# Router weights of token blocks 1 to 3: other steps for their transposes and copies, another queue for their stores

## The chip, the cores and the metric

The kernel runs on one core of a Trainium2 chip. The core has four engines that compute: TensorE (PE; its weight loads are shown apart as PEld), VectorE (DVE), ScalarE (ACT) and GpSimd (POOL). SyncE (SP) issues most DMA transfers. Each engine works through its own list of instructions in order, and the engines wait for each other on semaphores. The metric is device time of one launch in microseconds, lower is better.

## The reference

A block of a transformer in "macaron" form over 2048 tokens of 128 features: half a mixture-of-experts FFN, an attention with 16 heads, and the same FFN again.

```python
x = x + 0.5 * _L0_ffn_ref(_layernorm(x), router_w, router_b, w1, b1, w2, b2)
x = x + _L0_attn_ref(_layernorm(x), wq, wk, wv, wo_w, wo_b)
x = x + 0.5 * _L0_ffn_ref(_layernorm(x), router_w, router_b, w1, b1, w2, b2)

def _L0_ffn_ref(...):
    logits = hidden_states @ router_w + router_b            # 16 experts
    topw, topi = top_k(softmax(logits), 4); topw /= sum(topw)
    c = sum(one_hot(topi) * topw)                           # 2048 x 16, zero off the top 4
    for e in range(16):                                     # dense: every expert sees every token
        out += (gelu(x @ w1[e] + b1[e]) @ w2[e] + b2[e]) * c[:, e]
```

## The kernel before, in words

The program has three phases: the first FFN (names that begin with f1_), the attention (at_), and the second FFN (f2_); the profile writes f_ for both FFNs. `ffn_phase` is called twice, with `first` true and then false.

**An FFN.** The 2048 tokens are 4 blocks of 512 (`NB`, `BLK`). A unit is one half of one expert for one block: 16 experts times 2 halves are 32 units a block (`UNITS`), 128 units an FFN. A unit takes these steps:

- TensorE, `mids` (L703): three matmuls into a bank of `mid`. The fp32 product is made of a high and a low part of the weights and of the activations: w1h by hh, w1h by hl, w1l by hh.
- ScalarE, `gelu` (L390), into `g`.
- VectorE, `gate` (L558): g times the router weight of that expert, spread over all partitions, into `gc`. The spread weight comes from a bank of `cb` for units 0 to 9 of block 0, where TensorE makes it (`spread`, L710), and for all others from `c_all` in SBUF.
- ScalarE (L405): the high part `gh` of gc. VectorE (L569): the low part `gl`, which is gc less gh.
- TensorE (L769): three matmuls that add w2h by gh, w2h by gl and w2l by gh to `acc`. This text calls them the down matmuls.

Step u of TensorE issues `mids` of unit u+3, then the down matmuls of unit u (`LEAD` is 3). Step u of ScalarE is `gelu` of u+1, then `gh` of u. Step u of VectorE is `gate` of u+1, then `gl` of u. `blocks_loop` writes steps 0 to 9 of block 0 out in full (`TURN` is 10); the rest is a hardware loop over three turns and a tail. So a step cannot go ahead of its place: what stands in a list behind a waiting instruction waits too.

**The router weights.** VectorE ranks the logits, and forms `c2`, in token order (L505 to L532). Of each block of it TensorE makes four 128x128 transposes into the bank `aux` (`transpose_weights`, L724). ScalarE copies that bank twice: all of it to `c2T` (L395), which feeds the spreads and the bias matmuls (L763), and 16 rows of it to `cT` (L398, shown as hT), which goes to DRAM (`c_scratch`, L247, on SyncE's queue). From there SyncE loads a row, spread over 128 partitions, for each expert from the fifth on (L268). There is one bank `aux`, so the transposes of block b wait until both copies of block b-1 are made (L721, L722). Before the change the transposes of blocks 1, 2 and 3 stand in steps 0, 1 and 2 of TensorE, and both copies of a block in the same steps of ScalarE (L407 to L409).

**GpSimd in the first FFN.** It makes five of the eight low parts of the weights by itself, each 128x1024 (`split_low`, L300), for two of these the high part as well (L298). The last two of the five, quarter 3 of w1l and of w2l, are first read by the matmuls of units 24 and on.

**The second FFN's start.** The routing is in two parts: blocks 0 to 2, and block 3, whose logits stand in bank 3 of `mid`, which `mids` of unit 3 writes over. TensorE waits for both parts ahead of step 0 (L752); VectorE makes the last of block 3's c2 (`weigh(1)`) behind `gate(0, 0)` (L600 to L602).

Of the kernel before, what the change touches and what calls it, by code (L numbers as in the profile page):

```python
# [15 lines left out]
ALU = mybir.AluOpType  # L16
# [7 lines left out]
BLK = 512  # L24
# [102 lines left out]
def ffn_phase(nc, nm, dram, consts, x_tok, st, mv, rstd, ln, hT, stage, weights, c_scratch, first, ahead=None, scratch=None):  # L127
# [4 lines left out]
    with ExitStack() as ctx:  # L132
# [62 lines left out]
        if not first:  # L195
            s_out, s_out_last = sem("out"), sem("out_last")
            s_at, s_rd, s_o = sem("acc_transposed"), sem("rden"), sem("o")
            s_ot, s_oc, s_pr = sem("oT"), sem("oT_copied"), sem("projected")
# [11 lines left out]
        s_yt, s_xn = sem("y_transposed"), sem("x_new")  # L210
        s_lt, s_ltc, s_init = sem("logits_T"), sem("logits_T_copied"), sem("init")
# [3 lines left out]
        UNREAD = 8  # L215
        AT_END = 3
# [13 lines left out]
        def _(sp):  # L230
# [14 lines left out]
            for b in range(NB):  # L245
                sp.wait_ge(s_cT, b + 1)
                sp.dma_start(c_scratch[b], cT[:, b * BLK:(b + 1) * BLK]).then_inc(s_c_stored, 16)  # L247
            sp.wait_ge(s_c_stored, 16 * NB)
            sp.sem_inc(s_c_all[0], 16)
# [10 lines left out]
            def step(b, u):  # L260
# [3 lines left out]
                if u % HALVES or by_tensor_engine(b, u):  # L264
                    return
                sp.wait_ge(s_gc, b * UNITS + u - 6)
# [9 lines left out]
        def _(pool):  # L276
            if first:
# [6 lines left out]
                nc.gpsimd.tensor_copy(identr[:], ident[:]).then_inc(s_tables, 1)  # L284
            if not first:
                for b in range(NB - 1):
                    store(pool, b, s_out)
                pool.wait_ge(s_out, 16 * (NB - 1))
            if first:
# [15 lines left out]
                pool.wait_ge(s_c2, 1)  # L305
# [4 lines left out]
        def _(act):  # L310
# [89 lines left out]
            def step(b, u):  # L400
# [5 lines left out]
                if isinstance(b, int) and b == 0:  # L406
                    if u + 1 < NB:  # L407
                        copy_c2T(u + 1)
                        copy_cT(u + 1)  # L409
                    if u == TURN - 1:  # L410
                        act.wait_ge(s_c_stored, 16 * NB)
                elif u == 1:
                    copy_acc(b - 1)
# [21 lines left out]
        def _(dve):  # L435
# [64 lines left out]
            def rank(part):  # L500
# [5 lines left out]
                ch.link(nc.vector.tensor_tensor(eq[:, ts, :], LOGIT[part][:, ts, :], thr, ALU.is_equal))  # L506
# [107 lines left out]
        def _(pe):  # L614
# [134 lines left out]
            def step(b, u):  # L749
                last = isinstance(b, int) and b == NB - 1  # L750
                if isinstance(b, int) and (b, u) == (0, 0):
                    pe.wait_ge(s_c2, len(PARTS))  # L752
# [5 lines left out]
                if isinstance(b, int) and b == 0 and u + 1 < NB:  # L758
                    transpose_weights(u + 1)
# [12 lines left out]
                if u == 3:  # L772
                    if isinstance(b, int) and b == 0:
                        pe.wait_ge(s_c2T, NB)
                    else:
                        transpose_y(b - 1)
# [762 lines left out]
```

## Time and profile before

| | us |
|---|---|
| median of 3 runs | 1117.12 (1114.64 to 1117.29) |
| the profiled execution | 1116.16 |
| its span, first to last instruction | 1114.2 |
| busy TensorE / VectorE / ScalarE / GpSimd | 1080.0 / 1004.5 / 927.2 / 49.2 |
| first FFN | about 0 to 231 |
| second FFN | about 899 to 1114 |

The times in rows are microseconds from the span's start. The duration of a matmul is that of one whose neighbours overlap it: a new one of 512 columns starts about every 0.23 us. The bracket at the end of a row is the idle time of that engine before it, and what ended it.

### The profile page before, as it was taken

How to read it: one execution, taken by the hardware profiler on the slowest of the kernel's cores; microseconds unless marked ns; L12 is line 12 of the kernel's file. 1: busy time of each engine (PE TensorE's matmuls, PEld its weight loads, DVE VectorE, ACT ScalarE, POOL GpSimd, SP SyncE). 2: the span in 40 equal slices, each digit the busy share in tenths (PEclk: the TensorE clock that was granted, in tenths of full speed). 3: DMA queues.
4: the chain of work that ended last, by engine and by line, in shares of the span. 5: the costliest groups of instructions: out<-in, count | busy, mean ns of one | idle time of the engine just before them, and what ended most of it. 6: DMA issues, size and time to landing. Idle time of an engine off the chain costs nothing. (4 is left out here: it accounts for less than half of the span.)

```text
span 1114.2 us, 23027 instructions
## 1 busy us (share of the span) xinstructions
PE 1080.0 (97%) x8302; PEld 598.5 (54%) x8302; DVE 1004.5 (90%) x1408; ACT 927.2 (83%) x1664; POOL 49.2 (4%) x37
## 2 busy tenths in 40 slices
PE   8899999999999999999999999999999979999998
PEld 4587777855444344443434443444334447787876
DVE  6699898989999999999999999999995477898987
ACT  5788888842699999999999999999999767888886
POOL 5200000025100000000000000000000000000000
PEclk9999999999999999999999999999999999999999
DMA  8133322467100000000000000000000002233231
GB/s 216 39 92 93 92 87 85 142 210 256 39 12 1 11 11 11 1 11 11 11 1 11 11 11 1 12 11 1 1 2 1 1 2 64 93 103 95 94 99 53
DMA packets 38046, 58.51 MB, mean 53 GB/s; under 512 B 3808, under 2 KB 13152, under 8 KB 37920
## 3 DMA queue, kind: packets, MB, share of 16 engines
q1 hardware_dynamic: 37040, 56.05, 16.5%
q8 instruction: 59, 0.97, 0.4%
q0 software_dynamic: 240, 0.79, 0.2%
q10 hardware_dynamic: 672, 0.42, 0.1%
q14 instruction: 35, 0.29, 0.1%
HBM read 49.64 MB, written 9.70 MB: 53 GB/s over the span
## 5 line engine op out<-in xcount | busy, mean ns | idle before, releaser
L1121 DVE TENSOR_REDUCE at_mpart<-at_ring_ps 128x2 f32<-128x1024 f32 x512 | 582.5, 1217 | 6.6 <-PE at_ring_ps L1275 5.0
L1105 ACT ACTIVATE stage<-at_st_ps 128x512 f32<-128x512 f32 x1024 | 546.4, 597 | 42.0 <-PE at_st_ps L1299 25.6
L1299 PE MATMUL at_st_ps<-qm,kr 32*128 32x512 f32 x1024 | 323.7, 495 | 0.0
L1309 PE MATMUL at_acc_ps<-stage,at_v 128*9 128x256 f32 x4096 | 316.7, 381 | 6.4 <-ACT at_acc_s L1039 6.4
L1299 PEld LDWEIGHTS at_st_ps<-qm,kr 32*128 32x128 f32 x1024 | 159.0, 181 | 209.6 <-ACT stage L1105 145.9
L1275 PE MATMUL at_ring_ps<-kr,qm 32*128 32x512 f32 x1024 | 255.4, 495 | 1.6 <-DVE at_mpart L1121 1.6
L390 ACT ACTIVATE f_g<-f_mid_ps,b 128x512 f32<-128x512 f32 x256 | 177.0, 692 | 57.3 <-PE f_mid_ps L703 57.1
L558 DVE TENSOR_TENSOR f_gc<-f_g,f_c_all 128x512 f32<-128x512 f32 x236 | 163.3, 692 | 30.5 <-ACT f_g L390 15.2
L569 DVE TENSOR_TENSOR f_gl<-f_gc,f_gh 128x512 fp32r<-128x512 f32 x256 | 176.7, 690 | 0.3
L405 ACT CAST f_gh<-f_gc 128x512 fp32r<-128x512 f32 x256 | 156.4, 611 | 1.3 <-DVE f_gc L558 1.3
L1309 PEld LDWEIGHTS at_acc_ps<-stage,at_v 128*9 128x9 f32 x4096 | 61.3, 88 | 132.5 <-issue 70.9
L769 PE MATMUL f_acc_ps<-f_gh,w2h 128*128 128x512 f32 x256 | 103.6, 405 | 6.0 <-DVE f_gl L569 6.0
L703 PE MATMUL f_mid_ps<-f_hh,w1h 128*128 (+1 forms) x256 | 102.4, 400 | 1.5 <-DVE c L532 1.5
L1275 PEld LDWEIGHTS at_ring_ps<-kr,qm 32*128 32x128 f32 x1024 | 94.2, 181 | 14.2 <-DVE at_mpart L1121 9.6
L769 PE MATMUL f_acc_ps<-f_gl,w2h 128*128 128x512 f32 x256 | 101.8, 397 | 0.0
L703 PE MATMUL f_mid_ps<-f_hl,w1h 128*128 (+1 forms) x256 | 101.6, 397 | 0.0
L769 PE MATMUL f_acc_ps<-f_gh,w2l 128*128 128x512 f32 x256 | 101.6, 397 | 0.0
L703 PE MATMUL f_mid_ps<-f_hh,w1l 128*128 (+1 forms) x256 | 100.7, 393 | 0.0
L769 PEld LDWEIGHTS f_acc_ps<-f_gh,w2h 128*128 128x128 f32 x256 | 48.2, 188 | 22.6 <-DVE f_gl L569 11.7
L703 PEld LDWEIGHTS f_mid_ps<-f_hh,w1h 128*128 128x128 f32 x256 | 48.3, 189 | 14.4 <-DVE c L532 2.1
L769 PEld LDWEIGHTS f_acc_ps<-f_gh,w2l 128*128 128x128 f32 x256 | 48.2, 188 | 11.8
L703 PEld LDWEIGHTS f_mid_ps<-f_hh,w1l 128*128 128x128 f32 x256 | 48.3, 189 | 11.7
(195 smaller groups left out, 583.5 us busy)
## 6 DMA issues: line engine op xcount, KB each, us to landing
f_c_all<-c_scratch SPq DMA_DIRECT2D x118, 256.0 KB, 3.1
stage<-in_w SPq DMA_DIRECT2D x8, 512.0 KB, 8.2
kr<-k_scratch SPq DMA_DIRECT2D x16, 256.0 KB, 4.0
qm<-q_scratch SPq DMA_DIRECT2D x16, 256.0 KB, 2.6
stage<-in_rope SPq DMA_DIRECT2D x4, 512.0 KB, 7.9
k_scratch<-stage SPq DMA_DIRECT2D x6, 256.0 KB, 3.0
q_scratch<-at_by_gpsimd_hi SPq DMA_DIRECT2D x6, 256.0 KB, 2.5
x_tok<-in_x SPq DMA_DIRECT2D x4, 256.0 KB, 6.1
```

Of the source, the lines that this page charges most:

```text
L390: nc.scalar.activation(g[:, u % 2, :], mid[:, u % 4, :], ACT.Gelu, bias=b1[:, u % UNITS:u % UNITS + 1]).then_inc(s_gelu, 1)
L405: nc.scalar.copy(gh[:, u % 4, :], gc[:, u % 4, :]).then_inc(s_ghi, 1)
L558: nc.vector.tensor_tensor(gc[:, u % 4, :], g[:, u % 2, :], spread_c, ALU.mult).then_inc(s_gc, 1)
L569: nc.vector.tensor_tensor(gl[:, u % 4, :], gc[:, u % 4, :], f32(gh[:, u % 4, :]), ALU.subtract).then_inc(s_glo, 1)
L703: mm = nc.tensor.matmul(mid[:, u % 4, :], wp[:, w], hp[:, ts], start=(n == 0), stop=(n == 2))
L769: mm = nc.tensor.matmul(acc[:], wp[:, w], gp[:, u % 4, :], start=False, stop=(u == UNITS - 1 and n == 2))
L1105: nc.scalar.activation(probs[:, 2 * (T % DEEP) + head // 2, head % 2 * BLK:(head % 2 + 1) * BLK], st_ps[:, n % SCORES, :], ACT.Exp, scale= ...
L1121: nc.vector.tensor_reduce(part[:, 2 * pair:2 * pair + 2, t, c], ring[:, bank], AX_X, ALU.max).then_inc(s_red, 1)
L1275: mm = nc.tensor.matmul(ring[:, bank, n, :], qm[g][rows, t * P:(t + 1) * P], kr[rows, g, c * BLK:(c + 1) * BLK], start=True, stop=True)
L1299: nc.tensor.matmul(st_ps[:, n % SCORES, :], kr[rows, g, s * P:(s + 1) * P], qm[g][rows, :], start=True, stop=True).then_inc(s_st, 1)
L1309: mm = nc.tensor.matmul(acc[QUAD * h:QUAD * h + VW, at:at + HALF], v[:, s, g * HG + h, :], probs[:, 2 * ((G * STEPS + s) % DEEP) + h // 2, ...
```

## The change

- ScalarE's copies of block 1, 2 and 3 to c2T stand in steps 2, 5 and 8, those to cT in steps 3, 6 and 9 (`SPREAD_COPY`). TensorE's transposes of these blocks stand in steps 1, 4 and 7 (`TRANSPOSE_AT`).
- SyncE stores block 0 alone, and its store itself raises the semaphore that a bare increment raised before. GpSimd's queue stores blocks 1 to 3. SyncE waits for these stores at unit 0 of blocks 1 to 3, ScalarE ahead of its first overwriting of that place.
- In the first FFN GpSimd's list has the three stores ahead of its last two low parts, where a wait for c2 was.
- The comparison with the threshold raises a semaphore of its own. Ahead of step 0 TensorE waits for that (both parts), not for c2 of both parts. c2 of block 3 is waited for at its transposes in step 7.

```diff
-            for b in range(NB):
-                sp.wait_ge(s_cT, b + 1)
-                sp.dma_start(c_scratch[b], cT[:, b * BLK:(b + 1) * BLK]).then_inc(s_c_stored, 16)
-            sp.wait_ge(s_c_stored, 16 * NB)
-            sp.sem_inc(s_c_all[0], 16)
+            sp.wait_ge(s_cT, 1)
+            sp.dma_start(c_scratch[0], cT[:, 0:BLK]).then_inc(s_c_all[0], 16)
+            sp.wait_ge(s_c_all[0], 16)
...
+                if u == 0:
+                    sp.wait_ge(s_c_stored, 16 * (NB - 1))
...
+            def store_weights():
+                for b in range(1, NB):
+                    pool.wait_ge(s_cT, b + 1)
+                    pool.dma_start(c_scratch[b], cT[:, b * BLK:(b + 1) * BLK]).then_inc(s_c_stored, 16)
+
             if not first:
+                store_weights()
...
-                pool.wait_ge(s_c2, 1)
+                store_weights()
                 for c, m in AFTER_ROUTING:
                     split_low(c, m)
...
+        TRANSPOSE_AT, SPREAD_COPY = (1, 4, 7), (2, 5, 8)
...
                 if isinstance(b, int) and b == 0:
-                    if u + 1 < NB:
-                        copy_c2T(u + 1)
-                        copy_cT(u + 1)
-                    if u == TURN - 1:
-                        act.wait_ge(s_c_stored, 16 * NB)
+                    if u in SPREAD_COPY:
+                        copy_c2T(SPREAD_COPY.index(u) + 1)
+                    if u - 1 in SPREAD_COPY:
+                        copy_cT(SPREAD_COPY.index(u - 1) + 1)
                 elif u == 1:
+                    act.wait_ge(s_c_stored, 16 * (NB - 1))
                     copy_acc(b - 1)
...
-                ch.link(nc.vector.tensor_tensor(eq[:, ts, :], LOGIT[part][:, ts, :], thr, ALU.is_equal))
+                nc.vector.tensor_tensor(eq[:, ts, :], LOGIT[part][:, ts, :], thr, ALU.is_equal).then_inc(s_compared, 1)
+                dve.wait_ge(s_compared, part + 1)
...
                 if isinstance(b, int) and (b, u) == (0, 0):
-                    pe.wait_ge(s_c2, len(PARTS))
+                    pe.wait_ge(s_compared, len(PARTS))
...
-                if isinstance(b, int) and b == 0 and u + 1 < NB:
-                    transpose_weights(u + 1)
+                if isinstance(b, int) and b == 0 and u in TRANSPOSE_AT:
+                    transpose_weights(TRANSPOSE_AT.index(u) + 1)
```

How the lists read. TensorE, first FFN, step 0 before (L703 is `mids` of unit 3, L724 the transposes, L763 the bias, L769 the down matmuls):

```order
L703 MATMUL f1_mid_ps<-f1_hh,w1h 128x512 [waits f1_small_lo,f1_c2]
L703 MATMUL f1_mid_ps<-f1_hl,w1h 128x512
L703 MATMUL f1_mid_ps<-f1_hh,w1l 128x512
L724 MATMUL f1_aux_ps<-ident,c2 128x128 [waits f1_cT,f1_c2T,f1_c2]
L724 MATMUL f1_aux_ps<-ident,c2 128x128 x3
L763 MATMUL f1_acc_ps<-f1_c2T,b2h 128x512 [waits f1_acc_copied]
L763 MATMUL f1_acc_ps<-f1_c2T,b2l 128x512
L769 MATMUL f1_acc_ps<-f1_gh,w2h 128x512 [waits f1_weights_lo_by_pool,f1_gl]
```

The same place after the change (line numbers are nine higher), and on to the transposes of block 1 in step 1:

```order
L712 MATMUL f1_mid_ps<-f1_hh,w1h 128x512 [waits f1_small_lo,f1_compared_with_threshold]
L712 MATMUL f1_mid_ps<-f1_hl,w1h 128x512
L712 MATMUL f1_mid_ps<-f1_hh,w1l 128x512
L772 MATMUL f1_acc_ps<-f1_c2T,b2h 128x512 [waits f1_acc_copied]
L772 MATMUL f1_acc_ps<-f1_c2T,b2l 128x512
L778 MATMUL f1_acc_ps<-f1_gh,w2h 128x512 [waits f1_weights_lo_by_pool,f1_gl]
L778 MATMUL f1_acc_ps<-f1_gl,w2h 128x512
L778 MATMUL f1_acc_ps<-f1_gh,w2l 128x512
L712 MATMUL f1_mid_ps<-f1_hh,w1h 128x512 [waits f1_gelu]
```

The transposes are gone from step 0 and the bias follows `mids` directly. The wait ahead of `mids` of unit 3 names the comparison and not c2.

ScalarE, first FFN, steps 0 to 2 before (L405 is `gh`, L395 and L398 the two copies, L390 `gelu`):

```order
L405 CAST f1_gh<-f1_gc 128x512 [waits f1_down,f1_gc]
L395 CAST f1_c2T<-f1_aux_ps 128x512 [waits f1_c2_transposed]
L398 COPY hT<-f1_aux_ps 16x512
L390 ACTIVATE f1_g<-f1_mid_ps,b1 128x512 [waits f1_mid]
L405 CAST f1_gh<-f1_gc 128x512 [waits f1_down,f1_gc]
L395 CAST f1_c2T<-f1_aux_ps 128x512 [waits f1_c2_transposed]
L398 COPY hT<-f1_aux_ps 16x512
```

ScalarE, first FFN, steps 0 to 3 after the change (L413 is `gh`, L403 and L406 the copies, L398 `gelu`):

```order
L413 CAST f1_gh<-f1_gc 128x512 [waits f1_down,f1_gc]
L398 ACTIVATE f1_g<-f1_mid_ps,b1 128x512 [waits f1_mid]
L413 CAST f1_gh<-f1_gc 128x512 [waits f1_down,f1_gc]
L398 ACTIVATE f1_g<-f1_mid_ps,b1 128x512 [waits f1_mid]
L413 CAST f1_gh<-f1_gc 128x512 [waits f1_down,f1_gc]
L403 CAST f1_c2T<-f1_aux_ps 128x512 [waits f1_c2_transposed]
L398 ACTIVATE f1_g<-f1_mid_ps,b1 128x512 [waits f1_mid]
L413 CAST f1_gh<-f1_gc 128x512 [waits f1_down,f1_gc]
L406 COPY hT<-f1_aux_ps 16x512
```

A step has at most one copy behind its `gh`; two of three steps had both before, and the first copy has moved from step 0 to step 2.

GpSimd, first FFN, from its third low part on, before (stage holds the weights as loaded):

```order
L300 TENSOR_TENSOR w1l<-stage,w1h 128x1024 [waits f1_hi_by_pool]
L298 CAST w1h<-stage 128x1024 [waits f1_w1_3,f1_c2]
L300 TENSOR_TENSOR w1l<-stage,w1h 128x1024 [waits f1_hi_by_pool]
L298 CAST w2h<-stage 128x1024 [waits f1_w2_3]
L300 TENSOR_TENSOR w2l<-stage,w2h 128x1024 [waits f1_hi_by_pool]
```

And after the change:

```order
L308 TENSOR_TENSOR w1l<-stage,w1h 128x1024 [waits f1_hi_by_pool]
L290 DMA c_scratch<-hT 16x512 [waits f1_cT] x3
L306 CAST w1h<-stage 128x1024 [waits f1_w1_3]
L308 TENSOR_TENSOR w1l<-stage,w1h 128x1024 [waits f1_hi_by_pool]
L306 CAST w2h<-stage 128x1024 [waits f1_w2_3]
L308 TENSOR_TENSOR w2l<-stage,w2h 128x1024 [waits f1_hi_by_pool]
```

The four operations now stand behind three stores, of which the last waits for ScalarE's copy in step 9.

## Rows read from the trace of the kernel before

**Rows 1.** The page: busy time, share of the span, instructions of each engine.

```profile
PE 1080.0 (97%) x8302; PEld 598.5 (54%) x8302; DVE 1004.5 (90%) x1408; ACT 927.2 (83%) x1664; POOL 49.2 (4%) x37
```

**Rows 2.** The instructions in order of time, first FFN, two steady units.

```profile
60.15 0.69 DVE L558 TENSOR_TENSOR f_gc<-f_g,f_c_all 128x512 f32<-128x512 f32 x1
60.53 0.40 PE L769 MATMUL f_acc_ps<-f_gh,w2h 128*128 128x512 f32 x1
60.73 0.69 ACT L390 ACTIVATE f_g<-f_mid_ps,b 128x512 f32<-128x512 f32 x1 [0.20 <-PE f_mid_ps L703]
60.76 0.68 DVE L569 TENSOR_TENSOR f_gl<-f_gc,f_gh 128x512 fp32r<-128x512 f32 x1
...
61.93 0.40 PE L769 MATMUL f_acc_ps<-f_gh,w2h 128*128 128x512 f32 x1
```

**Rows 3.** The same view, first FFN, steps 0 to 3: TensorE where it waits.

```profile
39.62 0.50 PE L769 MATMUL f_acc_ps<-f_gh,w2h 128*128 128x512 f32 x1 [1.64 <-DVE f_gl L569]
...
41.36 0.60 PE L724 MATMUL f_aux_ps<-ident,c 128*128 128x128 f32 x4
...
41.71 0.48 PE L769 MATMUL f_acc_ps<-f_gh,w2h 128*128 128x512 f32 x1
...
45.27 0.50 PE L769 MATMUL f_acc_ps<-f_gh,w2h 128*128 128x512 f32 x1 [1.32 <-DVE f_gl L569]
...
47.58 0.51 PE L769 MATMUL f_acc_ps<-f_gh,w2h 128*128 128x512 f32 x1 [0.41 <-DVE f_gl L569]
```

**Rows 4.** The same view, first FFN, steps 0 and 2: the other three engines.

```profile
36.64 2.38 POOL L300 TENSOR_TENSOR w2l<-stage,w2h 128x1024 fp32r<-128x1024 f32 x1
...
37.57 0.59 ACT L395 CAST f_c2T<-f_aux_ps 128x512 fp32r<-128x512 f32 x1
37.57 1.99 DVE L569 TENSOR_TENSOR f_gl<-f_gc,f_gh 128x512 fp32r<-128x512 f32 x1
...
38.18 0.58 ACT L398 COPY hT<-f_aux_ps 16x512 f32<-16x512 f32 x1
...
41.99 0.59 ACT L395 CAST f_c2T<-f_aux_ps 128x512 fp32r<-128x512 f32 x1 [2.01 <-PE f_aux_ps L724]
```

**Rows 5.** GpSimd's instructions in order of time, end of the first FFN's routing.

```profile
32.09 1.04 POOL L298 CAST w1h<-stage 128x1024 fp32r<-128x1024 f32 x1 [4.75 <-DVE c L532]
...
35.52 1.04 POOL L298 CAST w2h<-stage 128x1024 fp32r<-128x1024 f32 x1
```

**Rows 6.** The instructions in order of time, second FFN, its start.

```profile
915.37 0.21 DVE L506 TENSOR_TENSOR f_eq<-f_mid_ps,f_top 128x64 f32<-128x64 f32 x1
...
915.38 0.66 PE L724 MATMUL f_aux_ps<-ident,c 128*128 128x128 f32 x4 [1.59 <-DVE c L532]
...
916.71 0.96 PE L710 MATMUL f_cb_ps<-f_c2T,onehot 128*128 128x512 f32 x2
...
919.14 0.79 PE L703 MATMUL f_mid_ps<-f_hh,w1h 128*128 128x512 f32 x1 [1.46 <-DVE c L532]
...
919.60 0.68 DVE L569 TENSOR_TENSOR f_gl<-f_gc,f_gh 128x512 fp32r<-128x512 f32 x1
...
922.29 0.63 PE L769 MATMUL f_acc_ps<-f_gh,w2h 128*128 128x512 f32 x1
922.72 0.63 PE L769 MATMUL f_acc_ps<-f_gl,w2h 128*128 128x512 f32 x1
...
930.86 0.50 PE L769 MATMUL f_acc_ps<-f_gh,w2h 128*128 128x512 f32 x1 [0.42 <-DVE f_gl L569]
```

**Rows 7.** Busy time by stretch: length, each engine's busy us, granted clock, DMA share, GB/s.

```profile
917.00:918.00 1.00, 0.68 (x2) 0.01 (x1) 0.69 (x4) 0.83 (x2) 0.00 (x0) 0.52 0.00 0
...
923.00:924.00 1.00, 1.00 (x4) 0.76 (x4) 0.39 (x1) 1.00 (x2) 0.00 (x0) 0.57 0.13 29
```

**Rows 8.** The instructions in order of time, second FFN, a store from GpSimd's queue.

```profile
980.27 0.92 POOL L222 DMA_DIRECT2D out<-x_tok  x1 [696.28 <-DVE x_tok L587]
...
980.51 0.69 DVE L569 TENSOR_TENSOR f_gl<-f_gc,f_gh 128x512 fp32r<-128x512 f32 x1
```

More of the change, by code:

```diff
@@ L196, in ffn_phase @@
             s_out, s_out_last = sem("out"), sem("out_last")
-            s_at, s_rd, s_o = sem("acc_transposed"), sem("rden"), sem("o")
+            s_at, s_o = sem("acc_transposed"), sem("o")
             s_ot, s_oc, s_pr = sem("oT"), sem("oT_copied"), sem("projected")
@@ L210, in ffn_phase @@
         s_yt, s_xn = sem("y_transposed"), sem("x_new")
+        s_compared = sem("compared_with_threshold")
         s_lt, s_ltc, s_init = sem("logits_T"), sem("logits_T_copied"), sem("init")
@@ L771, in step @@
                 mm.then_inc(s_down, 1)
[L772 to L776, printed above, removed]
+                if u == 3 and not (isinstance(b, int) and b == 0):
+                    transpose_y(b - 1)
             def transpose_y(b):
```

## The prediction

> **What bounds the kernel now.** I read the page's busy times first, then TensorE's waits in the two stretches that the change touches (steps 0 to 9 of each FFN), then all engines there in order of time, and the granted clock. TensorE is busy 97% of the span and VectorE 90% [rows 1]. In a steady stretch of an FFN the down matmuls of two units begin at 60.53 and 61.93 [rows 2]: 1.40 us a unit, six matmuls at about 0.23, without a gap. TensorE sets this pace. VectorE is close behind: gate and gl start 0.61 apart when they follow each other (60.15, 60.76), so it needs 1.22 of the 1.40. The gl that starts at 60.76 ends at 61.44, and its down matmuls begin at 61.93. So VectorE's lead over TensorE is 0.49 us, and it can win back 0.18 a unit.
>
> At the start of the first FFN's units TensorE waits three times for gl: 1.64 before 39.62, 1.32 before 45.27, 0.41 before 47.58 [rows 3]. The reader is to see two causes in the rows of the other engines [rows 4]. The first gl takes 1.99 instead of 0.68: it starts at 37.57, while GpSimd's subtraction runs from 36.64 to 39.02, and ends 0.54 after it. The later ones come from ScalarE: in each of steps 0 to 2 it makes both copies of aux (37.57 and 38.18, 0.6 each) before the next gelu, and waits 2.01 us for the transposes ahead of the copy at 41.99.
>
> In the second FFN TensorE waits 1.59 us until 915.38 for the first c2 and 1.46 until 919.14 for the last [rows 6]. From 917 on its granted clock is half, 1.2 instead of 2.4 GHz, and it is full again shortly before 924 [rows 7]; the clock fell behind the first of these waits. At half clock a matmul starts every 0.43 (922.29, 922.72) [rows 6].
>
> **Part 1: transposes and copies spread, first FFN.** The same number of matmuls and copies runs; only waits can go. Without the copies, ScalarE can take gelu and gh one after the other, and GpSimd has nothing to do at 37.57, so gl of unit 0 takes 0.68 and ends at 38.26. The down matmuls of unit 0 begin about 0.05 later (as 39.62 follows 39.56), at 38.3. From there to the down matmuls of unit 3 TensorE has three units (4.20), two spreads (0.23 each, as any matmul of 512) and one block's transposes (0.35, from 41.36 to the next matmul at 41.71 [rows 3]): 5.0, so they begin at 43.3 instead of 47.58. Two blocks' transposes are still to come, 0.6. Gain 47.58 - 43.3 - 0.6 = 3.7.
>
> Is something else late then? ScalarE idles 0.20 a unit in the steady stretch [rows 2], and as the end of one instruction lies beside the start of the next, it can spare about 0.3. Two copies in three steps are 1.2 against 0.9, and the lead pays the rest: laid out step by step, gl of units 3 to 9 ends 0.1 to 0.4 before TensorE wants it. I cost it at nothing; if it fails, it is 0.3 a block, 0.9 for three.
>
> **Part 2: the same and the new wait, second FFN.** The comparison of block 3 ends at 915.58, so mids of unit 3 follows the two spreads of 916.71, at 917.2, and not at 919.14 [rows 6]. But gl of unit 0 stays where it is: VectorE makes the last c2 ahead of gate 1 and gl 0 (919.60 to 920.28) [rows 6]. So TensorE waits there instead, and the down matmuls of unit 0 begin at 920.3 and not at 922.29. I let the clock be half until 923.9, as before: down 1.29, mids 1.29, spread 0.43, transposes 0.65 bring it to 924.0. Then at full clock down, mids, down, mids and a spread, 4 x 0.70 + 0.24: the down matmuls of unit 3 begin at 927.0 and not at 930.86. Less the 0.6 still to come: gain 3.3.
>
> **Part 3: GpSimd's four operations move into the loop.** This is the price. Before, they ran from 32.09 to 39.02 [rows 4, 5], mostly while VectorE had nothing to do, and cost the long gl. After, they stand behind the third store, which waits for ScalarE's copy in step 9. By the walk of part 1 that copy ends at about 52.2, and the store takes GpSimd up to 0.92 [rows 8]: they begin near 53. There gate reads c_all, so from now on both of VectorE's operations of a unit read two tensors in SBUF, as the long gl did (gates that read cb in PSUM did not grow). Their length is twice a conversion of 1.04 and a subtraction of 2.38, 6.84, with 0.08 between the two (35.52 + 1.04, 36.64) [rows 4, 5].
>
> What a hold costs: VectorE stands still for it, less the lead. One lead of 0.49 is spent, and 0.18 a unit is won back over some five units, 0.9: 6.84 - 0.49 - 0.9 = 5.4. From below: if the four come well apart and the lead and the idle 0.18 are there each time, 6.84 - 4 x 0.67 = 4.2; if VectorE lets GpSimd in only where it would be idle and TensorE feels none of it, 0. From above: 6.8, with the lead already spent on the copies. Below zero there is nothing, since no work goes. I take 5.4, near the one row that shows a hold (1.99 - 0.68 = 1.31 of VectorE's time lost for 1.45 of overlap). The four are not late themselves: w1l's quarter is first wanted in step 21, some 12 units or 17 us after 53.
>
> The Trainium skill has a rule for this (SBUF — State Buffer, Who interferes with whom): a VectorE instruction with two SBUF inputs and a GpSimd instruction that reads SBUF exclude each other for the whole instruction, whichever starts first. The trace agrees, with 1.99 us for that gl. By this rule part 3 costs nearly its full length; by a rule of shared bandwidth it would be a fraction of it.
>
> **Part 4: stores and waits.** Three stores of 16x512 go from SyncE's queue to GpSimd's in each FFN. A gl that ran beside such a queue entry kept its 0.69 [rows 8], so I charge nothing to VectorE. SyncE is free earlier; VectorE did not wait for c_all before. The added waits (SyncE's at unit 0, ScalarE's ahead of its copy of acc) come some 30 us after the last store: 0. Behind SyncE's stand the loads of c_all, behind ScalarE's the copy of acc and so the gelus, so a late store would show at once.
>
> **The sum.** -3.7 - 3.3 + 5.4 = -1.6 us against the profiled execution, 1116.16 (span 1114.2 and 1.96 around it): 1114.6. The median shown is 0.96 above the profiled execution; against it I forecast 1117.12 - 1.6 = 1115.5.
>
> **The rivals.**
> - *The holds cost nothing.* GpSimd works in VectorE's idle time or beside it. For it: VectorE has 0.18 idle a unit. Against it: the long gl. Time: 1117.12 - 7.0 = 1110.1.
> - *The clock does not fall in the second FFN.* TensorE waits less before 919, though now before 920.3. At full clock the walk of part 2 gives 925.3 instead of 927.0: 1.7 more, 1113.8.
> - *The clock falls in the first FFN too.* The holds make TensorE stand 5.4 us out of some 14, and before, a wait of 1.59 us stands 1.6 us ahead of the fall at 917. But 1.64 and 1.32 us at 39 and 45 brought none. If it falls for as long as in the second FFN, 6.9 us, it costs up to half: +3.4, 1118.9.
> - *GpSimd gets no turn (the slower side).* If VectorE's operations follow one another so closely that GpSimd is kept out from step 9 to step 21, TensorE stands at mids of unit 24. Then VectorE empties its three units (3.7), GpSimd makes quarter 3 of w1l (3.5), and the next two operations hold VectorE while TensorE lives on its three steps (about 1.9 left): 9.1 in place of 5.4, and the clock falls, 3.4. -7.0 + 9.1 + 3.4 = +5.5, 1122.6. It decides from the point at which GpSimd has not ended its second operation by step 21. Against it: VectorE idles in every unit.
>
> **Chances.** The forecast 0.52, its own range 1113.5 to 1117.5; holds free 0.12; no fall in the second FFN 0.13; a fall in the first 0.15; GpSimd kept out 0.08. Within 0.3%, 3.4 us, a measurement of this kernel can't tell a change. Faster than 1113.8: the free holds, half of the third case and the forecast's edge, 0.26. Slower than 1120.5: the last case and an edge of the fourth, 0.10. Same: 0.64. For the range I leave out the free holds and the kept-out case: 1111.5 to 1119.8.
>
> **What would show it.** Part 1: the first gl at 0.7, the down matmuls of unit 3 near 43.3, no wait for gl in steps 1 to 8. Part 2: mids of unit 3 near 917 relative to its start, a wait for gl before the down matmuls of unit 0. Part 3: GpSimd's four operations near 53 to 62, gates and gls of 1.5 to 4 us beside them, and TensorE waits for gl that sum to about 5. Part 3 is wrong if VectorE's operations there stay at 0.69, or if TensorE waits under 3 us; the forecast is wrong if GpSimd ends after 70, or if the clock shows half in the first FFN.

## The result and the profile after

| | before | after |
|---|---|---|
| median of 20 runs, us | 1115.47 (1114.64 to 1117.33) | 1120.44 (1116.31 to 1123.96) |
| ratio after / before, 95% interval | | 1.0032 [1.0022, 1.0041] |
| the profiled execution, its span | 1116.16, 1114.2 | 1116.31, 1114.4 |

The change made the kernel slightly slower, and the measured 1120.44 us lies outside the predicted range (1111.5 to 1119.8, with 1115.5 as the forecast). The ratio is near that of the runs' means (1.0031); that of the two medians is 1.0045, since the median of after lies in its slowest group of runs. Two later series of the same kernel gave 1.0010 and 1.0029. The profiled execution of after is its fastest run and looks like no change at all: the median lies 4 us above it. Most of what follows is about these 4 us. This text calls it a fall where TensorE's granted clock drops from full (2.4 GHz) to half (1.2 GHz), and a hold where VectorE or GpSimd is kept waiting by an instruction of the other. In all, 42 runs of the changed kernel were timed. They lie in three groups: 18 near 1116.5, 9 near 1118.1 and 15 near 1120.8, at mean granted clocks of 0.996 to 0.998, 0.994 to 0.996 and 0.992 to 0.995, mostly. Their common median is 1117.9, and which group is the middle one decides the median of a series. The kernel before shows a mean clock of 1.000 in 15 of the last 23 runs (median of these 1115.1); the changed one in none.

The page of after, its busy times, beside [rows 1]: TensorE is at 1079.2 and 1080.0 before, VectorE has 3.7 us more.

```profile
PE 1079.2 (97%) x8302; PEld 598.1 (54%) x8302; DVE 1008.2 (90%) x1408; ACT 925.9 (83%) x1664; POOL 53.3 (5%) x43
```

TensorE in order of time, after, first FFN (the duration is the second column, idle time stands in brackets), which answers to [rows 3]:

```profile
36.49 0.73 PE L719 MATMUL f_cb_ps<-f_c2T,onehot 128*128 128x512 f32 x2 [1.13 <-ACT f_c2T L403]
39.21 0.50 PE L778 MATMUL f_acc_ps<-f_gh,w2h 128*128 128x512 f32 x1 [0.82 <-DVE f_gl L578]
...
44.42 0.40 PE L778 MATMUL f_acc_ps<-f_gh,w2h 128*128 128x512 f32 x1
...
58.80 0.80 PE L778 MATMUL f_acc_ps<-f_gh,w2h 128*128 128x512 f32 x1 [3.24 <-DVE f_gl L578]
59.40 0.63 PE L778 MATMUL f_acc_ps<-f_gl,w2h 128*128 128x512 f32 x1
59.82 0.63 PE L778 MATMUL f_acc_ps<-f_gh,w2l 128*128 128x512 f32 x1
...
63.01 0.50 PE L778 MATMUL f_acc_ps<-f_gh,w2h 128*128 128x512 f32 x1 [1.28 <-DVE f_gl L578]
```

The waits of 1.32 and 0.41 of [rows 3] are gone, the first is 0.82 in place of 1.64, and no wait stands between 39.21 and the loop's entry near 55. In their place there is one of 3.24 and one of 1.28 us, where GpSimd's four operations now run. Behind the first, matmuls follow each other at 0.42 (59.40, 59.82) and not at 0.23: the clock falls inside that wait, at about 58.6, and is full again at 62.0. GpSimd and then VectorE there, after (VectorE's first row is the gl that took 1.99 in [rows 4]):

```profile
53.91 0.48 POOL L290 DMA_DIRECT2D c_scratch<-hT  x1 [4.35 <-ACT hT L406]
54.39 1.05 POOL L306 CAST w1h<-stage 128x1024 fp32r<-128x1024 f32 x1
55.52 2.67 POOL L308 TENSOR_TENSOR w1l<-stage,w1h 128x1024 fp32r<-128x1024 f32 x1
58.15 1.49 POOL L306 CAST w2h<-stage 128x1024 fp32r<-128x1024 f32 x1
59.72 2.69 POOL L308 TENSOR_TENSOR w2l<-stage,w2h 128x1024 fp32r<-128x1024 f32 x1
```

```profile
38.46 0.69 DVE L578 TENSOR_TENSOR f_gl<-f_gc,f_gh 128x512 fp32r<-128x512 f32 x1
...
54.59 1.40 DVE L567 TENSOR_TENSOR f_gc<-f_g,f_c_all 128x512 f32<-128x512 f32 x1 [0.76 <-ACT f_g L398]
55.92 2.83 DVE L578 TENSOR_TENSOR f_gl<-f_gc,f_gh 128x512 fp32r<-128x512 f32 x1
58.67 1.52 DVE L567 TENSOR_TENSOR f_gc<-f_g,f_c_all 128x512 f32<-128x512 f32 x1
60.11 2.84 DVE L578 TENSOR_TENSOR f_gl<-f_gc,f_gh 128x512 fp32r<-128x512 f32 x1
62.88 0.68 DVE L567 TENSOR_TENSOR f_gc<-f_g,f_c_all 128x512 f32<-128x512 f32 x1
```

Each of VectorE's operations ends some 0.5 us after one of GpSimd's: the two engines take strict turns, one instruction each, and three of GpSimd's own operations grow too (2.67, 1.49 and 2.69 against 2.38 and 1.04 in [rows 4, 5]; the first conversion keeps its 1.05).

The second FFN of after, which answers to [rows 6]. The clock is full here, 1.00 in both stretches of [rows 7]:

```profile
919.40 0.66 PE L733 MATMUL f_aux_ps<-ident,c 128*128 128x128 f32 x4 [1.62 <-DVE c L541]
...
920.73 0.73 PE L719 MATMUL f_cb_ps<-f_c2T,onehot 128*128 128x512 f32 x2
921.30 0.40 PE L712 MATMUL f_mid_ps<-f_hh,w1h 128*128 128x512 f32 x1
...
924.37 0.51 PE L778 MATMUL f_acc_ps<-f_gh,w2h 128*128 128x512 f32 x1 [1.74 <-DVE f_gl L578]
...
929.57 0.40 PE L778 MATMUL f_acc_ps<-f_gh,w2h 128*128 128x512 f32 x1
```

**A ledger.** To compare kernels piece by piece I read three lengths from each trace: P, the start of the first spread (35.60 before, 36.49 after); A, from there to the down matmuls of unit 15 in the first FFN; B, the same in the second. In all traces but those of e_pieces and after_look3 the span is P + A + B + 1018.2 to within 0.1, so there all that the edits do lies in A and B.

| kernel | P | A | B | half clock in A | span |
|---|---|---|---|---|---|
| before | 35.60 | 29.13 | 31.29 | none | 1114.2 |
| after, as profiled | 36.49 | 32.22 | 27.45 | 3.4 us | 1114.4 |
| e_early | 36.66 | 29.40 | 27.46 | 3.4 us | 1111.7 |
| e_late | 35.59 | 34.89 | 29.72 | 6.8 us | 1118.4 |
| e_memset | 36.19 | 26.57 | 27.46 | none | 1108.5 |
| e_pieces | 36.24 | 29.80 | 27.44 | none | 1114.4 |
| e_cut_steps | 36.62 | 26.63 | 27.21 | none | 1108.7 |

P is 35.6 to 36.8 in all traces but one. It is the length of the warm-up's 24 matmuls at the very start, 12.05 to 13.25, and some 23.5 more, so it follows the warm-up; no part of the change stands there. Only e_bunched has 38.69, with a warm-up of 13.52 and the clock at half for 3.4 us from 25.8 on, in the routing.

### The profile page after: what moved, and what is told of

Its sections match the earlier page's. It is cut to its first block and busy times, and to the rows that moved or that the text cites. A ratio compares the mean times of both kernels' runs of the same rounds, so it can differ in the third digit from the quotient of the medians.

```text
span 1114.4 us, 23022 instructions
## 1 busy us (share of the span) xinstructions
PE 1079.2 (97%) x8302; PEld 598.1 (54%) x8302; DVE 1008.2 (90%) x1408; ACT 925.9 (83%) x1664; POOL 53.3 (5%) x43
## 5 line engine op out<-in xcount | busy, mean ns | idle before, releaser
L398 ACT ACTIVATE f_g<-f_mid_ps,b 128x512 f32<-128x512 f32 x256 | 176.6, 690 | 55.4 <-PE f_mid_ps L712 55.2
L578 DVE TENSOR_TENSOR f_gl<-f_gc,f_gh 128x512 fp32r<-128x512 f32 x256 | 179.7, 702 | 0.3
L413 ACT CAST f_gh<-f_gc 128x512 fp32r<-128x512 f32 x256 | 156.5, 611 | 6.0 <-DVE f_gc L567 6.0
```

Of the source, the lines that this page charges most:

```text
L398: nc.scalar.activation(g[:, u % 2, :], mid[:, u % 4, :], ACT.Gelu, bias=b1[:, u % UNITS:u % UNITS + 1]).then_inc(s_gelu, 1)
L413: nc.scalar.copy(gh[:, u % 4, :], gc[:, u % 4, :]).then_inc(s_ghi, 1)
L578: nc.vector.tensor_tensor(gl[:, u % 4, :], gc[:, u % 4, :], f32(gh[:, u % 4, :]), ALU.subtract).then_inc(s_glo, 1)
```

## The experiments

Each run's number is the median of its series, with the ratio to the kernel before run beside it (its median was 1115.2 to 1115.7). Line numbers of an experiment can be some higher than those of after.

**e_early: the four operations back ahead of the loop.**

```diff
-                store_weights()
+                pool.wait_ge(s_c2, 1)
                 for c, m in AFTER_ROUTING:
                     split_low(c, m)
+                store_weights()
```

> The changed kernel with GpSimd's last two low parts put back ahead of the three stores, behind the wait for c2, as before the change. Everything else of the change stays. Theory A (the four GpSimd operations in the loop hold VectorE: 4.5 us of TensorE waits, and the clock falls after them): these waits vanish, the clock stays full in the first FFN after 40, the first gl takes about 2 us again; time 1110 to 1112, ratio to before 0.995 to 0.997. Theory B (spreading the copies or the stores from GpSimd's queue costs the time, the low parts do not): 1116 to 1120, no better than the changed kernel.

Measured: 1113.57 (1112.93 to 1113.83), ratio 0.9975 [0.9965, 0.9985]: faster than both kernels. The rest of the change is a gain, and the move of the four operations is the loss. VectorE and TensorE in e_early in order of time, and then its windows of 1 us, where the granted clock is the third number from the end:

```profile
38.63 1.99 DVE L579 TENSOR_TENSOR f_gl<-f_gc,f_gh 128x512 fp32r<-128x512 f32 x1
...
40.68 0.50 PE L779 MATMUL f_acc_ps<-f_gh,w2h 128*128 128x512 f32 x1 [2.12 <-DVE f_gl L579]
```

```profile
41.00:42.00 1.00, 1.00 (x6) 0.81 (x5) 1.00 (x3) 0.62 (x1) 0.00 (x0) 0.96 0.00 0
42.00:43.00 1.00, 1.00 (x4) 0.70 (x3) 1.00 (x2) 0.00 (x0) 0.00 (x0) 0.50 0.00 0
```

The down matmuls of unit 0 begin 4.02 after the first spread, as before, and yet the clock falls at about 41.9 where before it stayed full. Before, four transposes stood in that gap and the wait was 1.64; with them moved away it is 2.12.

**e_late: the kernel before, with only the four operations moved to the first steps of the loop.**

```diff
-                pool.wait_ge(s_c2, 1)
+                pool.wait_ge(s_gc, TURN + 1)
```

> The kernel before with one edit: GpSimd's last two low parts wait for gate of unit 10 (step 9) and not for c2. No copy, transpose or store moves. Theory A: gate and gl of units 10 to 13 take 1.4 to 2.8 us, TensorE waits 4 to 6 us there and the clock falls in at least some runs; less 1.3 for the first gl, 3 to 5 us slower than before, with more to it where the clock stays low: ratio 1.003 to 1.008. Theory B: no difference from before, 0.999 to 1.001.

Measured: 1120.92 (1119.55 to 1124.72), ratio 1.0054 [1.0039, 1.0068]. One of its six runs had a mean clock of 1.000: 1119.55. Against such runs of before in that series (1115.4) it is 4.2 slower, after a gain of 1.3 from the first gl, which is short here too: 5.5 us is the price of the holds alone, from that one run. The others lie 1 to 5 us higher, at clocks of 0.994 to 0.997. Its trace, of one of these others, shows waits of 2.12 and 2.54 and 6.8 us at half clock behind the first.

**e_memset: the four operations only write.** High and low part of the last four experts' weights are filled with zeros instead of made, so their product is missing; GpSimd is as long at work (8 us), and these fills read nothing.

```diff
-                    split_low(c, m)
...
+                    for part in (hi, dst, dst):
+                        last = nc.gpsimd.memset(f32(part[:, s]), 0.0)
...
+                    nc.gpsimd.memset(f32(dst[:, s]), 0.0).then_inc(s_wlo, 1)
```

> The changed kernel, but in place of the last two conversions and subtractions GpSimd writes zeros over the same four places, 8 fills of 128x1024 of about 0.9 us one after the other, at the same point behind the third store. So w1 and w2 of the last four experts are left out. The fills keep GpSimd busy for about 7 us, as the four operations did, but read nothing. Theory A1 (VectorE and GpSimd exclude each other where both read SBUF by a shared way): gates and gls beside the fills stay at 0.69, TensorE does not wait, the clock does not fall at 58: 1111 to 1112.5. Theory A2 (any GpSimd operation on SBUF holds VectorE): gates and gls of 1.3 to 1.6 us, 4 us or more of waits, 1116 to 1118. Theory C (SBUF bandwidth is shared, by bytes): longer by a part, 0.8 to 1.0 each.

Measured: 1111.38 (1110.75 to 1112.48), ratio 0.9965 [0.9952, 0.9978]. GpSimd's fills run to 62.05, and VectorE beside them keeps its length:

```profile
55.14 1.97 POOL L320 MEMSET w1l<- 128x1024 f32 x2
...
55.52 0.69 DVE L576 TENSOR_TENSOR f_gc<-f_g,f_c_all 128x512 f32<-128x512 f32 x1
56.12 0.69 DVE L587 TENSOR_TENSOR f_gl<-f_gc,f_gh 128x512 fp32r<-128x512 f32 x1
...
55.66 0.50 PE L787 MATMUL f_acc_ps<-f_gh,w2h 128*128 128x512 f32 x1 [0.38 <-DVE f_gl L587]
```

So it is GpSimd's reading of SBUF that holds VectorE, and neither its place in the list nor the stores. The rule named in the prediction (the Trainium skill, SBUF — State Buffer, Who interferes with whom) limits the exclusion to a GpSimd instruction that reads; the 0.69 beside the fills agrees. A is 26.57 here, and 32.22 in after with 3.4 us at half clock: part 3 costs 5.65, with that fall in it.

**e_pieces: the four operations in quarters of 256 columns.**

```diff
-                    split_low(c, m)
...
+                    for at in range(c * CH, (c + 1) * CH, PIECE):
+                        s = slice(at, at + PIECE)
+                        nc.gpsimd.tensor_copy(hi[:, s], src[:, s]).then_inc(s_hi_pool, 1)
...
+                        low = nc.gpsimd.tensor_tensor(dst[:, s], src[:, s], f32(hi[:, s]), ALU.subtract)
```

> The changed kernel, but each of the four late GpSimd operations is cut in four pieces of 256 columns (16 operations, conversion and subtraction in turn), at the same place. The data are the same. If VectorE and GpSimd take turns by whole instructions, one each, the sum of the holds is the same 6.8 us or a little more, but no single gl waits longer than 1.3 us: the longest wait of TensorE falls from 3.2 to below 1.5, while their sum stays at 3.5 to 5. If the fall of the clock comes from the long wait, it is shorter or absent: 1115 to 1116, with less spread. Rival: the sum alone matters and the clock falls as before: 1116.5 to 1118.

Measured: 1117.07 (1114.69 to 1119.12), ratio 1.0012 [1.0004, 1.0021]. The waits are one of 0.99 and seven of 0.28 to 0.30, and there is no half clock in the first FFN:

```profile
54.63 1.06 POOL L323 TENSOR_TENSOR w1l<-stage,w1h 128x256 fp32r<-128x256 f32 x1
...
56.29 0.50 PE L787 MATMUL f_acc_ps<-f_gh,w2h 128*128 128x512 f32 x1 [0.99 <-DVE f_gl L587]
58.24 0.50 PE L787 MATMUL f_acc_ps<-f_gh,w2h 128*128 128x512 f32 x1 [0.28 <-DVE f_gl L587]
```

A is 2.4 shorter than in after, but two more units behind it lose some 0.55 each, and the clock falls at the attention's start (293.6 to 297), which is told of below. That fall costs 1.6 (1114.4 less P + A + B + 1018.2 is 2.7, and 1.1 of it are the two units), and the span is after's 1114.4. In this trace, cutting the four takes away the fall in the first FFN, and not the holds: the sixteen pieces run from 54.13 to 69.33, where the four took 8 us.

**e_wait_c2: e_early, with the old wait for c2 ahead of step 0.**

```diff
-                    pe.wait_ge(s_compared, len(PARTS))
+                    pe.wait_ge(s_c2, len(PARTS))
```

> As the kernel with the low parts put back, and TensorE waits in step 0 for c2 of both parts again, not for the comparison. Only the second FFN's start should change. By the prediction's part 2, VectorE makes the last c2 ahead of gl of unit 0 in any case, so at full clock mids and bias of 1.2 us were beside that wait: 1 to 1.5 us slower than with the comparison (about 1112 to 1113), if the clock does not fall; where it falls in one and not the other, up to 3 us either way. Rival: the comparison's wait gave all of the 3.3 us of the second FFN, then it is 3 us or more slower.

Measured: 1113.95 (1113.28 to 1118.17), ratio 0.9986 [0.9977, 0.9995]. That is 0.4 above e_early, within its noise, and B is the same (27.44 against 27.46):

```profile
920.14 0.50 PE L713 MATMUL f_mid_ps<-f_hh,w1h 128*128 128x512 f32 x1 [1.69 <-DVE c L542]
...
921.42 0.42 PE L779 MATMUL f_acc_ps<-f_gh,w2h 128*128 128x512 f32 x1
```

TensorE waits 1.69 for c2 and then not at all for gl, where it waited 1.74 for gl alone: `mids` of unit 3 and the bias now run while VectorE makes gate 1 and gl 0, so nothing is lost. With spread steps the comparison's own semaphore is worth nothing. My expectation that it would cost 1 us or more was wrong.

**e_bunched: e_early, with transposes and copies back in steps 0, 1 and 2.** The opposite cut: stores and waits as after, the steps as before.

```diff
-                    if u in SPREAD_COPY:
-                        copy_c2T(SPREAD_COPY.index(u) + 1)
-                    if u - 1 in SPREAD_COPY:
-                        copy_cT(SPREAD_COPY.index(u - 1) + 1)
+                    if u + 1 < NB:
+                        copy_c2T(u + 1)
+                        copy_cT(u + 1)
...
-                if isinstance(b, int) and b == 0 and u in TRANSPOSE_AT:
-                    transpose_weights(TRANSPOSE_AT.index(u) + 1)
+                if isinstance(b, int) and b == 0 and u + 1 < NB:
+                    transpose_weights(u + 1)
```

> The low parts put back, and the transposes and copies of blocks 1 to 3 in steps 0 to 2 again, as before; the wait for the comparison and the stores from GpSimd's queue stay. It prices the spreading alone. By the marks of the traces at full clock (first spread to the down matmuls of unit 15): second FFN 29.7 against 27.45, 2.3 us; first FFN about 29.1 against 27.2 to 27.8, 1.5 to 2 us. So 3.5 to 4.5 slower than with the low parts put back alone: 1116 to 1118, or less where the clock falls less. Rival: the stores or the comparison's wait gave the gain; then it stays at 1113.6.

Measured: 1114.29 (1113.59 to 1116.39), ratio 0.9986 [0.9977, 0.9995], 0.7 above e_early, where I expected 3.5 to 4.5. Its trace is its slowest run, by its P; with full clock in both starts, its A is 28.68 and its B 28.73, so the spread steps are worth 1.27 in B. In A they are worth the same: from unit 0's down matmuls on, e_bunched takes 25.11 and e_keep, below, 23.85 at full clock. But in e_early A is 29.40, since a fall comes behind the one wait of 2.12, and in e_bunched waits of 1.19, 1.32 and 0.41 bring none. This is what ate the gain in the first FFN.

One thing more stands in these traces. With the old steps and the old wait B is 29.72 (e_late), with the old steps and the new wait 28.73. So the new wait brings 1.0 where the steps are bunched and nothing where they are spread: with both the old wait and spread steps (e_wait_c2) B is already 27.44. The two traces also differ in the queue of the stores, which no run changes alone.

**e_keep: e_early, with matmuls that nobody reads ahead of that wait.** They run on data that is ready, eight in the first FFN and seven in the second.

```diff
+                if isinstance(b, int) and (b, u) == (0, 0):
+                    pe.wait_ge(s_cT, 1)
+                    keep_busy(aux[:], 8 if first else 7)
```

> The changed kernel with GpSimd's last two low parts put back ahead of the stores, and in step 0 of both FFNs TensorE does 8 (first FFN) or 7 (second) idle matmuls of 512 columns into aux while it waits for the first gl. Clock theory: with the low parts put back the wait for gl was 2.1 us and the clock was half from about 42 to 45, at a price of 1.6 us by the marks of the trace; with the wait filled the clock stays full there, and the time falls by 1 to 1.7, to 1111.8 to 1112.6, with less spread. Rival: the fall there comes from the earlier gap of 1.13 us and the routing, not from this wait; then the clock falls all the same and the time is 1113.3 to 1113.9.

Measured: 1113.67 (1111.33 to 1115.16), ratio 0.9983 [0.9974, 0.9991]. In its trace the first FFN is at full clock, A is 27.88 and the span 1109.3: with TensorE kept busy the fall at 41.9 is gone. With e_early and e_wait_c2 (waits of 2.12 and 2.10, both with the fall) and e_cut (1.15, without), this speaks for the wait as its cause. It is one trace, though: three runs of eleven lie at 1111.4, as this trace does; the others lie at 1113.6 and above, most with a lower mean clock, and no trace shows where these lose it, in the same place or elsewhere. Even this one has 3.4 us at half clock, at 910 to 914, ahead of the second FFN's units.

```profile
39.80 0.50 PE L782 MATMUL f_acc_ps<-f_gh,w2h 128*128 128x512 f32 x1 [0.29 <-DVE f_gl L579]
...
42.00:44.00 2.00, 2.00 (x11) 1.62 (x10) 0.76 (x3) 1.81 (x4) 0.00 (x0) 1.00 0.25 93
```

**e_cut: e_early, with one subtraction of GpSimd cut in four.** It is the subtraction that makes the first gl long.

```diff
-                    split_low(c, m)
...
+                    PIECE = CH // 4 if m else CH
+                    for at in range(c * CH, (c + 1) * CH, PIECE):
+                        p = slice(at, at + PIECE)
+                        low = nc.gpsimd.tensor_tensor(dst[:, p], src[:, p], f32(hi[:, p]), ALU.subtract)
```

> As e_early (GpSimd's four operations back ahead of the loop), but the subtraction of the second weight's quarter 3 is issued as four pieces of 256 columns, so that VectorE's subtraction of gl(0) gets its turn between two pieces. In e_early that subtraction took 1.99 us and PE waited 2.12 us ahead of the first down matmuls, and the clock fell at 41.9. Theory (one long wait lets the clock fall): gl(0) takes about 1.0, the wait falls to about 1.2 us, no fall there, span about 1109.5 and median 1112 to 1112.5, 1.2 under e_early. Rival (the exclusion costs the same whatever the length of an operation): the wait stays at 2 us and the median at e_early's 1113.6.

Measured: 1112.41 (1111.34 to 1118.13), ratio 0.9983 [0.9971, 0.9995]. The first gl takes 1.02, the wait is 1.15, the clock stays full there, and A is 26.86, as the theory said. Two of its twelve runs lie at 1117.8 and 1118.1 with a mean clock of 0.993; where it fell in them no trace shows.

```profile
38.64 1.02 DVE L588 TENSOR_TENSOR f_gl<-f_gc,f_gh 128x512 fp32r<-128x512 f32 x1
...
39.71 0.50 PE L788 MATMUL f_acc_ps<-f_gh,w2h 128*128 128x512 f32 x1 [1.15 <-DVE f_gl L588]
```

**e_cut_steps: e_cut, with closer steps.**

```diff
-        TRANSPOSE_AT, SPREAD_COPY = (1, 4, 7), (2, 5, 8)
+        TRANSPOSE_AT, SPREAD_COPY = (1, 3, 5), (2, 4, 6)
```

> e_cut with the transposes at steps 1, 3, 5 and the copies at 2, 4, 6 in place of 1, 4, 7 and 2, 5, 8: no copy stands where the unrolled steps end. Theory (the 0.7 us lost at steps 10 and 11 comes of ScalarE's copy of step 9 being late): 0.5 us less in each feed-forward, the down matmuls of unit 15 at 27 us after the first spread in place of 27.45, median 0.5 to 1 under e_cut. Rival (the loss belongs to the step from unrolled code to the loop): nothing changes, and the closer steps bring back a wait of 0.3 to 0.5 us inside them.

Measured: 1110.85 (1110.48 to 1111.56), ratio 0.9961 [0.9948, 0.9974]: the best of all, 4.3 us under the kernel before. Only 0.25 a start comes from the edit itself (A 26.63, B 27.21). e_cut waits ahead of unit 10, e_cut_steps ahead of unit 8 (e_cut first, then e_cut_steps):

```profile
56.44 0.50 PE L788 MATMUL f_acc_ps<-f_gh,w2h 128*128 128x512 f32 x1 [0.38 <-DVE f_gl L588]
...
53.35 0.50 PE L788 MATMUL f_acc_ps<-f_gh,w2h 128*128 128x512 f32 x1 [0.17 <-DVE f_gl L588]
```

The wait has moved with ScalarE's last copy, from one step behind step 9 to one step behind step 7, and unit 10, at the loop's entry, has none. So the loss belongs to the copies and not to the entry; closer steps make it smaller, 0.5 in place of 0.7. The rest of the 1.6 us to e_cut goes with the clock, by the mean clocks alone: the five runs here have 0.998 and 0.999, e_cut's twelve 0.993 to 0.999. Five runs are few for it.

**e_cut_keep: e_cut_steps with three (seven) such filling matmuls.**

> e_cut_steps with matmuls on data that is ready, into a PSUM tile that nobody reads, ahead of the first down matmuls (3 in the first feed-forward of 128 rows, 7 in the later one), where PE waits for gl(0). They add no work to a path if they end before gl(0) does. Theory (waits let the clock fall): no stretch at half clock in either feed-forward, median 0 to 1.5 us under e_cut_steps, and its runs closer together. Rival (the clock falls for other reasons, as it did in the attention in e_keep): the same median within 0.5.

Measured: 1111.80 (1110.49 to 1114.56), ratio 0.9971 [0.9961, 0.9980]. A and B are those of e_cut_steps, and its runs spread wider, not closer. Where the wait is already short, filling it bought nothing.

**after_again, after_third and four single executions (after_look1 to after_look4): the changed kernel again, to find the median's 4 us.**

> The changed kernel once more. Its runs lay in groups at a mean clock of 0.997, 0.994 and 0.992 (about 1116.5, 1118.1 and 1120.9 us). If the profiled execution falls in the group of 0.992, its windows show where some 18 us at half clock lie: theory, in the first feed-forward from about 57 us, for 10 us or more, after the wait of 3.2 us for gl(2), and around the start of the second one, as after_again's trace began to show. Rival: in the attention or in the last stage, which the change doesn't touch.

> As the first look. If none of the looks is of 0.992, the stretches that they share (first feed-forward from about 58, start of the second) at least show what varies.

Measured: after_again 1116.66 (1115.93 to 1118.52, 11 runs), ratio 1.0010 [1.0001, 1.0019]; after_third 1117.85 (1116.33 to 1120.98, 7 runs), ratio 1.0029 [1.0017, 1.0041]; the single ones 1116.00, 1117.83, 1120.68 and 1116.31. Their seven traces, the first profile included, hold each of the three groups:

| time | traces | A | half clock in A | half clock at the attention's start | rest |
|---|---|---|---|---|---|
| 1116.0 to 1116.7 | 4 | 32.2 | 3.4 us | none | 1018.2 |
| 1117.83 and 1118.19 | 2 | 34.5 | 10.2 us | none | 1018.2 |
| 1120.68 | 1 | 34.6 | 10.2 us | 6.8 us | 1020.9 |

The granted clock of the slowest of them, after_look3 (third number from the end):

```profile
56.00:57.00 1.00, 0.00 (x0) 0.00 (x0) 1.00 (x1) 0.53 (x1) 1.00 (x1) 1.00 0.29 104
58.00:60.00 2.00, 1.91 (x5) 1.53 (x6) 2.00 (x3) 0.49 (x1) 1.92 (x2) 0.50 0.01 3
...
66.00:67.00 1.00, 1.00 (x4) 0.81 (x3) 1.00 (x2) 0.46 (x1) 0.00 (x0) 0.50 0.00 0
...
295.00:296.00 1.00, 1.00 (x6) 0.48 (x3) 1.00 (x2) 0.60 (x1) 0.00 (x0) 1.00 0.00 0
297.00:298.00 1.00, 1.00 (x3) 0.69 (x3) 1.00 (x2) 1.00 (x2) 0.00 (x0) 0.50 0.00 0
```

So the theory was half right. The long fall in the first FFN is there: in the three traces that have it the clock falls at 57.0 to 57.2, again inside the wait of 3.24, and is full again only at 67.3 to 67.5. The rival was right for the rest: the other stretch lies at the start of the attention, whose code the change doesn't touch, and the second FFN is at full clock. (Three of the seven traces, after_look3 not among them, have 3.4 us at half clock just ahead of the second FFN's first spread, 917 to 921 in after_again; their rest is 1018.2 all the same, so it costs nothing that can be seen.) At the attention's start TensorE waits 1.09 in every kernel (before at 289.19). In after_look3:

```profile
294.80 0.50 PE L1281 MATMUL at_ring_ps<-kr,qm 32*128 32x512 f32 x2 [1.09 <-DVE at_mpart L1127]
```

In after_look2, at 1117.83, the same wait ends at 294.68, and the clock stays full. The fall that follows at about 296.2 in the one and not in the other costs 2.7. That the other 14 runs near 1120.8 have this fall too is read from their times and mean clocks; one trace shows it. Why it comes in one run and not in another, and why the fall in A is 3.4 us in four traces and 10.2 in three, is open. The four with the short one began their spreads at 36.2 to 36.7, the three with the long one at 35.7 to 35.9; seven traces show that they go together, not why. So a longer A comes with a P that is some 0.6 shorter, and the first two groups are 1.6 apart where A differs by 2.3.

## Why the prediction was wrong, step by step

The step that failed is the one on the clock: the forecast let it stay full in the first FFN. The parts come first, since with their prices at full clock and the falls taken apart the groups come out. From the full-clock runs of before, 1115.1: part 1 gives -2.56 (29.13 to e_memset's 26.57), part 2 -2.27 (29.72, the B of e_late with the old steps at full clock, to 27.45), part 3 +5.65. That is 1115.9, and the fastest group lies at 1115.9 to 1116.9. With the long fall, 2.3 more (34.5 against 32.2), 1118.2: the second. With the attention's, 2.7 more, 1120.9: the third, in which the median of the 20 runs fell. P is left out of these sums; it moves them by some tenths.

**Part 1** forecast a gain of 3.7; 2.56 was measured, half of it the first gl (1.3) and half the spread (1.26). Up to unit 3 its walk held: the first gl at 0.69 (38.46 in after), the down matmuls of unit 3 at 7.93 after the first spread where the prediction has 7.7, no wait in steps 1 to 8. What failed in it is the term "I cost it at nothing": behind ScalarE's copies of steps 8 and 9 TensorE waits 0.38 for gl of unit 10, and 0.7 is lost there, the wait included. The rest of the 1.1 are 0.2 up to unit 3 and some 0.2 for the two later blocks of transposes, for which 0.3 each was allowed and which take more. The prediction's own price for late copies, 0.9, was the better one.

**Part 2** forecast 3.3 against the profiled execution; 3.84 was measured against it (31.29 to 27.45). The wait for gl took the place of the one for c2, as forecast: 1.74 us ahead of the down matmuls of unit 0. That the clock stays half until some 924 was wrong, for in none of after's seven traces did it fall in the steps; that was the rival of 1113.8, with its step right and its size 1.2 too large, mostly for the same loss ahead of unit 10. More costly was the base. The fall at 917 [rows 7] that the sum was made against belongs to the profiled execution of before, and 15 of 23 runs, with a mean clock of 1.000, have none. Against those the part brings 2.27. The base of the forecast was too high for the same reason: 1117.12 was the median of three runs, and the full-clock runs lie at 1115.1, 2.0 lower.

**Part 3** forecast 5.4, in a range of 0 to 6.8. Measured: 5.65 in after's fastest group, 5.5 in e_late at full clock. The mechanism was right: TensorE's waits grew by 3.24 + 1.28 - 0.38 = 4.1, and the rest are matmuls at half clock between them. The size is in part luck. GpSimd's four took 7.9 in place of 6.84, as both engines pay; and 2.25 of that did not reach TensorE, in place of 0.49 + 0.9. Two errors of about 1 us cancel. Forecast near 53 to 62, the four ran from 54.39 to 62.41.

**Part 4**, stores and waits at nothing: a store from GpSimd's queue took 0.48 to 0.66, and VectorE's operations beside it kept 0.68 or 0.69. Nothing speaks against it, but no run takes the stores back alone.

**The clock** is the step that failed. The forecast kept it full in the first FFN, on the ground that waits of 1.64 and 1.32 had brought no fall, and gave the fall a chance of 0.15 at one price of 3.4. It is there in all seven traces of the changed kernel, and no run of 42 has a mean clock of 1.000; half clock in the first FFN was also one of the prediction's own signs of being wrong. The rows ahead of the prediction spoke for it: the holds were forecast to stop TensorE for 5.4 us in sum out of some 14, and the longest wait in [rows 3] was 1.64. Where it lasts 3.4 us it costs about 0.2 (5.65 against e_late's 5.5 at full clock), since the wait of 1.28 that ends at 63.01 stands behind it, and faster matmuls would only have waited longer there. Where it lasts 10.2 us it costs 2.3 more. And it comes with a second one at the attention's start, which the prediction did not have at all: 2.7 us, in a third of the runs by their times. In the third group the two make 5.0 of the 5.8 us above before's full-clock runs.

**The number.** Against full-clock runs the base was 2.0 too high, the two gains 2.2 too large and part 3 0.25 too small. These nearly cancel, so that without the falls the sum would be 1115.9, 0.4 from the forecast. That nearness is luck; the miss of 4.9 us is that of the falls.

## What to carry to other kernels

Where one engine's instructions exclude another's, their length sets the longest wait: cutting the single one in the way of the first gl took 1 us off that wait, and moving all four behind it cost more than it gained. Judge an edit by the longest single wait that it leaves on TensorE as well as by their sum, for spreading the copies took waits of 1.32 and 0.41 out of a start and left one of 2.12, behind which the clock fell. And a profiled execution is one draw: before summing against it, ask whether its granted clock shows a fall that other runs lack. Runs of before at 0.997 or 0.998 lay 0.5 to 2 us above those at 1.000 here, and runs of after at 0.992 some 4 us above those at 0.998.

## What the runs showed of the hardware that I had not expected

- Two engines that exclude each other took turns instruction by instruction here, and both paid: the second conversion took 1.49 in place of 1.04, the subtractions 2.67 and 2.69 in place of 2.38, beside VectorE's 1.40 to 2.84 in place of 0.69. GpSimd was not kept out, though VectorE had work ready.
- The same wait is followed by a fall in one run and not in the next: 1.09 us at 294.80 and at 294.68. Here the clock changed in a stage that the edit had only shifted.
- The warm-up's 24 matmuls take 12.08 us in one trace and 13.09 in another, at a granted clock of 1.00 throughout in both; over all traces they take 12.05 to 13.52. This moves P by up to 1.5 us, more than many edits are worth. The rows of before, then of e_cut_steps:

```profile
2.60 12.08 PE L619 MATMUL f_aux_ps<-c 128*128 128x512 f32 x24 [2.60 <-POOL c L278]
...
2.60 13.09 PE L638 MATMUL f_aux_ps<-c 128*128 128x512 f32 x24 [2.60 <-POOL c L280]
```
